# The first head's queries and keys from one 128-wide product, batch 0's keys moved by VectorE

## The diff under test

Head 0's query and key weights now lie side by side: the host lays the weights out head by head, 64 columns of queries and then 64 of keys, and one product of 128 columns gives queries in the upper 64 partitions of a bank and keys in the lower 64. Of batches 1 to 3 ScalarE moves both; of batch 0 it moves the queries, and VectorE the keys, between the statistics of batch 1 and those of batch 2. The keys' bias is loaded a second time, into the lower partitions, and GpSimd reads the weights of a pair in four runs of 64 instead of two of 128.

```diff
@@ GpSimd
             def fill_weights(pair):
-                pair_w = w_in[:, 0:2 * D].rearrange("p (k d) -> p k d", k=2)[:, :, pair * P:(pair + 1) * P]
-                own(nc.gpsimd.tensor_copy(W_HIGH[pair], pair_w))
-                split_low(W_LOW[pair], pair_w, W_HIGH[pair]).then_inc(w_ready, 1)
+                pair_w = w_in[:, pair * 2 * P:(pair + 1) * 2 * P].rearrange("p (h k d) -> p k h d", h=2, k=2)
+                high, low_ = (w.rearrange("p k (h d) -> p k h d", h=2) for w in (W_HIGH[pair], W_LOW[pair]))
+                own(nc.gpsimd.tensor_copy(high, pair_w))
+                split_low(low_, pair_w, high).then_inc(w_ready, 1)
@@ ScalarE
             def head0(b):
-                act.wait_ge(h0_mm, 1)
-                act.sem_inc(h0_mm, -1)
-                activation(q0T[b % 2][:, :], bank[6][0:HD, :], ACT.Identity, scale=-0.125, bias=bq_neg[0:HD, 0:1])
-                act.wait_ge(h0_mm, 1)
-                act.sem_inc(h0_mm, -1)
-                activation(k0T[b % 2][:, :], bank[7][0:HD, :], ACT.Identity, bias=b_in[0:HD, PAIRS:PAIRS + 1])\
-                    .then_inc(h0_ready, 1)
+                act.wait_ge(h0_mm, b + 1)
+                last = activation(q0T[b % 2][:, :], bank[6][0:HD, :], ACT.Identity, scale=-0.125,
+                                  bias=bq_neg[0:HD, 0:1])
+                if b:
+                    last = activation(k0T[b % 2][:, :], bank[6][HD:P, :], ACT.Identity, bias=bk_first)
+                last.then_inc(h0_ready, 1)
@@ TensorE
             def head0(b):
                 pe.wait_ge(xnT_read, 1)
                 pe.sem_inc(xnT_read, -1)
-                mm(bank[6][0:HD, :], w_in[:, 0:HD], xnT_all[:, b * T:(b + 1) * T], start=True, stop=True)\
-                    .then_inc(h0_mm, 1)
-                mm(bank[7][0:HD, :], w_in[:, D:D + HD], xnT_all[:, b * T:(b + 1) * T], start=True, stop=True)\
+                mm(bank[6][:, :], w_in[:, 0:P], xnT_all[:, b * T:(b + 1) * T], start=True, stop=True)\
                     .then_inc(h0_mm, 1)
...
             pe.wait_ge(h0_ready, 1)
             pe.sem_inc(h0_ready, -1)
+            pe.wait_ge(k0_ready, 1)
             head0_scores(0)
@@ VectorE
                 moments(lambda t: x[:, b * NT + t, :], b)
                 if b == 0:
                     normalise(lambda t: x[:, t, :], 0, lambda t: xn0[:, t, :]).then_inc(xn_ready, 1)
+                if b == 1:
+                    dve.wait_ge(load_w, 16 * len(LOAD_W))
+                    dve.wait_ge(h0_mm, 1)
+                    v.tensor_scalar(k0T[0][:, :], bank[6][HD:P, :], bk_first, None, ALU.add).then_inc(k0_ready, 1)
...
-        "w_in": i["L0_attn_W_attn"][0:2 * D].T,
+        "w_in": i["L0_attn_W_attn"][0:2 * D].reshape(2, H, HD, C).transpose(3, 1, 0, 2).reshape(C, 2 * D),
```

More of the change, by code:

```diff
@@ L78, in program @@
         w_v = w_in[:, 2 * D:3 * D]
-        b_in = sb("b_in", [P, 3 * PAIRS])
+        b_in = sb("b_in", [P, 3 * PAIRS + 1])
+        bk_first = b_in[HD:P, 3 * PAIRS:3 * PAIRS + 1]
         bq_neg = sb("bq_neg", [P, PAIRS])
@@ L206, in program @@
         h0_ready = sem("h0_ready")
+        k0_ready = sem("k0_ready")
         s0_mm = sem("s0_mm")
@@ L1579, in _ @@
             result(row_of(B - 1))
-_SHAPES = {"x": (P, B * NT, C), "w_in": (C, 2 * D), "w_v": (C, D), "b_in": (P, 3 * PAIRS), "w_proj": (P, PAIRS, C), "xwq": (C, C),
+_SHAPES = {"x": (P, B * NT, C), "w_in": (C, 2 * D), "w_v": (C, D), "b_in": (P, 3 * PAIRS + 1), "w_proj": (P, PAIRS, C), "xwq": (C, C),
            "xwk": (CD, C), "xwv": (CD, C), "xwo": (C, C), "ctxT": (CD, B, XKV), "w_r": (C, E), "w1": (C, E, FF),
@@ L1594 @@
         "x": i["x"].reshape(B * NT, P, C).transpose(1, 0, 2),
-        "w_in": i["L0_attn_W_attn"][0:2 * D].T,
+        "w_in": i["L0_attn_W_attn"][0:2 * D].reshape(2, H, HD, C).transpose(3, 1, 0, 2).reshape(C, 2 * D),
         "w_v": i["L0_attn_W_attn"][2 * D:].T,
-        "b_in": i["L0_attn_b_attn"].reshape(3 * PAIRS, P).T,
+        "b_in": np.concatenate([i["L0_attn_b_attn"].reshape(3 * PAIRS, P).T,
+                                np.tile(i["L0_attn_b_attn"][D:D + HD], 2)[:, None]], axis=1),
         "w_proj": i["L0_attn_W_proj"].T.reshape(PAIRS, P, C).transpose(1, 0, 2),
```

## The computation

```python
qkv = layernorm(x) @ W_attn.T + b_attn          # 128 -> 3 * 1024
q, k, v = split(qkv)                            # 16 heads of 64
att = q @ k.T / 8                               # causal
S = relu(att[:, 0]); S[first column, diagonal] = 0
FF = cumsum(S shifted down by one row)          # [B, 512, 512]
att = att - FF[:, None]
keep = the (at most 102) smallest FF of each row, and the diagonal
att = where(keep, att, -inf)
x = x + softmax(att) @ v @ W_proj.T + b_proj
...
```

## The kernel as it stood

| | |
|---|---|
| median of 3 runs | 605.57 us (604.7 to 608.4) |
| the profiled execution | 604.56 us |
| its span | 602.9 us |
| its mean granted clock of TensorE | 0.983 |
| busy: PE, DVE, ACT, POOL | 92%, 75%, 59%, 42% |

### Profiler output for the unedited kernel

One profiled execution on the slowest core, in us unless ns is written; L12 is line 12 of the kernel. 1 busy time (PEld: TensorE's weight loads), 2 busy tenths in 40 slices (PEclk: granted clock), 3 DMA queues, 4 the chain that ended last, 5 costly groups with the idle time before them and its releaser, 6 DMA issues. The chain is left out here.

```text
span 602.9 us, 11008 instructions
## 1 busy us (share of the span) xinstructions
PE 555.1 (92%) x3320; PEld 371.2 (62%) x3320; DVE 451.0 (75%) x1628; ACT 356.0 (59%) x916; POOL 250.9 (42%) x365
## 2 busy tenths in 40 slices
PE   2899769999999999999999999998878999999994
PEld 0555545566666666666666666665555777877673
DVE  3799989999679999679999756555635748577542
ACT  1465468878878878878888877877660031311201
POOL 2447556663563443563443466557641211202000
PEclk9899979999999999999999999999988999999998
DMA  8200000000000000000000000000000000000000
GB/s 287 102 1 2 1 1 2 1 2 1 2 1 2 2 1 2 1 2 1 1 2 1 2 1 2 1 2 1 1 2 0 1 2 18 1 1 17 2 17 18
DMA packets 4426, 7.58 MB, mean 13 GB/s; under 512 B 601, under 2 KB 3193, under 8 KB 4114
## 3 DMA queue, kind: packets, MB, share of 16 engines
q1 hardware_dynamic: 4370, 6.90, 3.4%
HBM read 5.85 MB, written 1.05 MB: 11 GB/s over the span
## 5 line engine op out<-in xcount | busy, mean ns | idle before, releaser
L657 ACT ACTIVATE prob<-neg,low 128x384 f32<-128x384 f32 (+3 forms) x256 | 140.8, 555 | 20.2 <-DVE low L1277 20.2
L1235 DVE MATCH_REPLACE8 work<-best,work 128x131 f32<-128x131 f32 (+1 forms) x208 | 97.6, 481 | 0.0
L870 PE MATMUL bank<-ident,prob 128*128 128x128 f32 x640 | 87.3, 276 | 9.3 <-DVE low L1277 5.6
L1227 DVE MAX8 best<-work 128x8 f32<-128x131 f32 (+1 forms) x208 | 89.0, 485 | 4.9 <-POOL work L407 4.6
L870 PEld LDWEIGHTS bank<-ident,prob 128*128 128x128 f32 x640 | 74.9, 142 | 23.7 <-DVE low L1277 6.1
L662 ACT COPY probT<-bank 128x512 f32<-128x512 f32 x160 | 87.0, 586 | 1.4 <-PE bank L870 1.4
L390 POOL TENSOR_TENSOR qkl<-qk,qkh 128x512 fp32r<-128x512 f32 x64 | 82.1, 1284 | 11.6 <-POOLq L360 10.5
L421 POOL CAST qkh<-qk 128x512 fp32r<-128x512 f32 x64 | 39.2, 613 | 113.7 <-ACT qk L617 113.7
L849 PE MATMUL bank<-probT,VP 128*64 128x128 f32 (+3 forms) x512 | 76.6, 442 | 0.0
L1277 DVE CUSTOM_DVE_ANT_0 neg<-bank,room 128x512 f32<-128x512 f32 (+3 forms) x128 | 55.9, 484 | 24.7 <-PE bank L837 24.7
L1277 DVE CUSTOM_DVE_ANT_0 neg<-bank,bias 128x512 f32<-128x512 f32 (+3 forms) x128 | 55.6, 482 | 12.0 <-PE bank L837 9.8
(11 more groups left out here) (204 smaller groups left out, 1112.4 us busy)
## 6 DMA issues: line engine op xcount, KB each, us to landing
w<-in_w SPq DMA_DIRECT2D x1, 2048.0 KB
x<-in_x SPq DMA_DIRECT2D x4, 256.0 KB, 6.0
w_in<-in_w_in SPq DMA_DIRECT2D x1, 1024.0 KB, 5.7
out<-bias SPq DMA_DIRECT2D x4, 256.0 KB, 2.3
w_proj<-in_w_proj SPq DMA_DIRECT2D x1, 512.0 KB
w_in<-in_w_v SPq DMA_DIRECT2D x1, 512.0 KB
w<-in_w SPq DMA_DIRECT2D x1, 256.0 KB
xwq<-in_xwq SPq DMA_DIRECT2D x1, 64.0 KB
```

The costliest lines, as they stand in the source:

```text
L657: activation(tile(prob[h], t), tile(neg[h], t), ACT.Exp, scale=-1.0, bias=low[h][:, t:t + 1], accum_out=total[:, t, h:h + 1]).then_inc(exp ...
L870: ins = nc.tensor.transpose(to[:, first + (t - k) * P:first + (t - k + 1) * P], prob[h][:, QOFF[t] + k * P:QOFF[t] + (k + 1) * P], ident[: ...
L1227: v.max(best[:, t, :], row).then_inc(pick_own[t], 1)
L1235: v.match_replace(row, best[:, t, :], row, MARK).then_inc(pick_own[t], 1)
```

## Expected

The prediction took two chains ahead of the loop, meeting at 79.77 us, as the bound: the slip fits into VectorE's 2 us wait, the second chain gives back at most 0.9; sum -0.7 us, so 604.9 us, between 603.2 and 606.9.

## On the chip

Slower: a run takes 0.71% more time than it did.

The changed kernel took 609.32 us, the median of 22 executions (604.83 to 614.18), against 605.13 us of the kernel before in as many (600.24 to 608.4). The ratio is 1.0071, with a 95% interval from 1.0045 to 1.0097: the change makes the kernel slower by about 4 us. The forecast of 604.9 us, between 603.2 and 606.9, missed it.

The account below looks back on a forecast made before the run.

Parts of the forecast that it names:

- the second chain: Filling of the other batches on TensorE, ScalarE and GpSimd before the loop; claimed not to inherit the slip, about 1 us sooner.
- the slip: VectorE's move of batch 0's keys delays its statistics by about 1.4 us, masks and pruning by about 1.1 us.
- the 1.10 us ahead of TensorE's work at 28.71 us: TensorE's wait in the opening, read as for loaded weights; 1.10 us to spare, to keep the slip from the second chain.
- The gain on the second chain: Batches 2 and 3 each lose a 1.02 us product; chain about 1 us sooner, giving back at most 0.9 us.
- The 2 us of VectorE's wait at 79.77 us: Where both chains meet, VectorE waits 2.00 us for GpSimd's subtraction; a pruning 1.1 us later was to fit inside.
- The first chain: Batch 0's queries and keys over masked scores to VectorE's pruning, until about 77 us; claimed about 1.1 us later.
- the earlier scores: Batch 0's scores start some 1.7 us sooner; claimed to buy nothing, as the first mask waits for GpSimd's own work.
- The strongest adverse case: Second chain held where it was, VectorE's slip over 2 us, 1.2 us and loop shifts kept: 607.5 us.

## Afterwards

### Why the prediction was wrong

**The main cause.** The kernel is slower because TensorE's clock falls to half for some 13.6 us early in the opening stage, in about half of the executions. Each batch's two 64-wide products became one. Before, ScalarE moved batch 1's queries while TensorE still formed the keys, and TensorE stood 1.10 us; after, both moves follow the one product, and it stands 1.71 us. Then the granted clock is 0.50 from 31.9 to 45.5 us in the profile, with TensorE fully busy, and the work that ends the opening stage comes 8.2 us later, some 6.8 us of it by the half clock. In 11 of 22 executions of the changed kernel the mean clock is 0.978 or less, with a mean span of 611.0 us against 604.5 us in the others: 6.5 us in half of the executions, or 3.3 of the 4 us by which the mean spans differ (607.8 against 603.7 us). (One of the 11 was profiled; that the others fell at the same place is read from their clocks and spans.) One product for batch 1, read by nobody and put back behind the merged one, brought the kernel to 605.17 us, a ratio of 1.0001 (0.9974 to 1.0028) to the kernel before on the same chip, and no execution in 12 with a clock under 0.98; the same product for batch 0 left 608.4 us, a ratio of 1.0037 (1.0005 to 1.0069), and 5 of 12 with 0.974 or less.

The Trainium skill, "TensorE: Matmul & The Clock Gate", section "Part 1: The HAM clock gate", says that "the default state is throttled, and activity releases the throttle", and that the same kernel shows different numbers of throttled matmuls from run to run. The runs agree with the second, by the 11 of 22; the trace agrees with the first only in part, since the clock stayed at half for 13.6 us in which TensorE was busy without a break.

**The step that failed: the second chain was thought to be shielded, and to gain.** The forecast told two chains apart: the first from batch 0's queries and keys over the masked scores to VectorE's pruning, the second the preparation of the other batches on TensorE, ScalarE and GpSimd. It expected VectorE's move of batch 0's keys to delay the first by over 1 us (the slip), and the second to come 1 us sooner. It came 8.2 us later. The smaller part of this is the slip. The forecast read the 1.10 us ahead of TensorE's work at 28.71 us (the first of its products with the loaded rows) as a wait for loaded weights, and took it that the slip would end there. Several waits stand in a row in that place, and the row names only the last. It was ScalarE's move of batch 1's keys, from 27.73 to 28.41 us, that TensorE waited for, 0.30 us before its start; in the changed kernel that move ends at 30.05 us, and TensorE starts at 30.35, again 0.30 us behind it. TensorE's sums of the masked scores stand ahead of batch 1's product in its program, so the second chain took over the slip (1.24 us, with all second products back and no half clock), and the wait grew instead of giving way.

**The gain on the second chain** (1 us from the lost products) is the larger part, and was the wrong way round: at the place of batch 1 the lost product had kept TensorE busy under ScalarE's move. Without it the pause was 1.71 us, and the half clock followed, 6.8 us in place of the gain. The forecast counted products in time at full clock and put the clock's change at nothing without a reason.

**The 2 us of VectorE's wait at 79.77 us** were to take in the slip. They didn't: with all second products back, so that no half clock interferes, the first mask and GpSimd's late subtraction are both 1.24 us later than before, and VectorE waits 2.00 us as ever. With batch 1's product alone back it waits 1.57 us, so 0.43 us were taken in there. Both chains start at the same masks.

**What was right.** The first chain: the earlier scores bought nothing, since the first mask waits for GpSimd's own work. (The forecast put it straight behind the last power step, which ended at 17.87 us; three small steps of GpSimd, until 18.80 us, stand between.) VectorE's statistics slipped by 1.45 us (1.4 forecast), the mask by 1.30 (1.1 forecast). That the first figure fits is partly luck. The forecast named a wait until 13.61 us and a move of 0.6 us, which make 1.1 us; VectorE stood 1.06 us and then moved the keys in 0.76 us. And batch 1's rows had come 0.47 us sooner than in the profile before (11.34 for 11.81 us); counted from there the statistics slipped by 1.92 us. But all this is the small part: with batch 0's keys moved by VectorE in the kernel before, and the keys' product put first for it, the time was 605.87 us, a ratio of 1.001 (0.9983 to 1.0036); and with the keys given to ScalarE in the changed kernel the mask came at 18.36 us, and 4 of 12 executions still had a clock of 0.974 or less, the profiled one with the half clock at the same place.

**The range.** It was built from microseconds of work, 603.2 to 606.9 us. The strongest adverse case, 607.5 us, had VectorE's slip and some shifts in it, and no change of the clock, though the profile before already shows one: 0.50 from 20 to 22 us.

**What stays open.** Why the clock stays at half so long under full load. And why a pause of 1.68 us made by one ScalarE move more in the kernel before, with both products ahead of it, gave no clock under 0.98 in 12 executions (605.72 us). That it takes the lost product and the pause together would fit, but is not shown: this kernel ran on another chip than the other experiments, where no kernel with the fall was run beside it. The executions differ in their later falls as well: the profiled ones have between none and three stretches of half clock behind the loop, while TensorE works. The rest of the loss, spans of 604.5 against 603.7 us where the clock did not fall, may be the slip, which put the kernel with all second products back 1.6 us behind through the whole loop of its profile; but by the times no run tells it from nothing.

### What to carry to other kernels

A product taken away from TensorE is not only time saved: see what ran under it, and what TensorE's pause there becomes without it. Where several waits stand in a row ahead of an instruction, find which ended last by the ends of all candidates, here 28.41 us plus 0.30, before calling a delay absorbed. And look at the clock of every execution beside its time: two groups of spans, 604.5 and 611.0 us, say more than one median.

### What the runs showed of the hardware

One product of about 1 us that nobody reads took the loss of the changed kernel away (605.17 us, ratio to before 1.0001); TensorE's pause there was 0.71 us with it and 1.71 us without. The half clock went on for 13.6 us of full load here, and in another profile, with the product of batch 0 back, only from about 30.4 to 33.8 us, under full load as well.

The granted clock reads 1.00 at the start of each trace, where the products show otherwise: batch 0's score products took 4.63 us in the changed kernel at 14.60 us, as they do at a clock of 0.50, in a stretch that reads 1.00. In the profile of the kernel before they took 2.39 us; but with one ScalarE move more in that kernel, which comes only later, they took 4.61 us, so this start differs between executions. There the durations, not the clock column, tell the clock. So the scores of batch 0, which began 1.87 us earlier than before, ended at 19.23 us, 0.37 us later.
